# Transformer block with modulated norm: the content rows of the score operands, interleaved and copied in six pieces

## The edit

For each of the three kinds the rows of the two sides (stack[..., 0, :] from Q, stack[..., 1, :] from K) were copied together into 16 neighbouring partitions. Now each side has its own copy of 128 KB, and the kinds take turns over the 48 partitions: kind `part` has the rows 48 + part, 51 + part, and so on. The contraction sums the same products in another order of rows.

```diff
-    STACK_DMAS = 3
+    STACK_DMAS = 6
     STAGED = 16 * 6
     LOADED = 16 * STACK_DMAS
...
-        def content_part(g, part):
+        def content_part(g, part, side):
 
-            one, two = ((Q_HI, K_HI), (Q_HI, K_LO), (Q_LO, K_HI))[part]
-            at = CONTENT_AT + HD * part
-            return (stack[g][at:at + HD, :, :, :].rearrange("p j a s -> p (j a s)"),
-                    slice(J * HD * (g % 2), J * HD * (g % 2 + 1)), slice(one, two + 1, two - one))
+            which = ((Q_HI, K_HI), (Q_HI, K_LO), (Q_LO, K_HI))[part][side]
+            return (stack[g][CONTENT_AT + part:CONTENT_AT + 3 * HD:3, :, side, :],
+                    parts[J * HD * (g % 2):J * HD * (g % 2 + 1), g // 2, which, :])
...
                 for part in which:
-                    to, rows, columns = content_part(g, part)
-                    move(to, parts[rows, g // 2, columns, :], stack_loaded[g])
+                    for side in range(2):
+                        move(*content_part(g, part, side), stack_loaded[g])
...
                         act.wait_ge(lo_done, 2)
-                        to, rows, columns = content_part(0, 1)
-                        nc.scalar.dma_start(to.bitcast(f32), parts[rows, 0, columns, :].bitcast(f32)).then_inc(stack_loaded[0], 16)
+                        for side in range(2):
+                            to, source = content_part(0, 1, side)
+                            nc.scalar.dma_start(to.bitcast(f32), source.bitcast(f32)).then_inc(stack_loaded[0], 16)
```

## What the kernel has to compute

```python
h = _layernorm(x) * (1 + ca) + sa
x = x + ga * attn(h)            # below
h = _layernorm(x) * (1 + cb) + sb
x = x + gb * ffn(h)             # silu(h W1') * (h W3'), Walsh-Hadamard transform, W2'

# attn:
kv_latent = x @ w_kv_down
k_c = (kv_latent @ w_kv_up_k).reshape(b, s, HEADS, HEAD_DIM)
v_c = (kv_latent @ w_kv_up_v).reshape(b, s, HEADS, HEAD_DIM)
q_c = (x @ w_q_down @ w_q_up).reshape(b, s, HEADS, HEAD_DIM)
k = jnp.concatenate([k_c, apply_rope(x @ w_k_rope)], axis=-1)   # rotary part shared by the heads
q = jnp.concatenate([q_c, apply_rope(x @ w_q_rope)], axis=-1)
scores = jnp.einsum('bqhd,bkhd->bhqk', q, k) * scale
attn = jax.nn.softmax(scores, axis=-1)
out = jnp.einsum('bhqk,bkhd->bqhd', attn, v_c) @ w_out
```

## The kernel as it stood

| | |
|---|---|
| median of 3 runs | 837.79 us (836.51 to 838.44) |
| profiled execution, its own time | 842.96 us |
| span of the profile | 841.1 us |
| granted TensorE clock, mean | 0.974 |
| PE busy | 801.7 us (95%) |
| VectorE, ScalarE, GpSimd busy | 519.1, 457.8, 385.6 us |
| DMA packets | 40529, 52.99 MB |
| share of 16 DMA engines, SyncE's queue | 36.6% |
| stack<-parts | 95 issues on SyncE's queue, 1 on ScalarE's, 256 KB each |

### Its profile

The page is one execution under the profiler, slowest core; times in us unless marked ns, Lnnn a source line. Parts: engine busy times, 40 slices in busy tenths (PEclk is TensorE's granted clock), DMA queues, the critical chain, the costliest instruction groups (busy, mean ns, idle before and its releaser), DMA issues.

```text
span 841.1 us, 12425 instructions
## 1 busy us (share of the span) xinstructions
PE 801.7 (95%) x4324; PEld 549.0 (65%) x4324; DVE 519.1 (62%) x926; ACT 457.8 (54%) x854; POOL 385.6 (46%) x299
## 2 busy tenths in 40 slices
PE   4689989999999999999999998998999999999997
PEld 4345545655655655655655654468898988989887
DVE  2768857868868878778778775574424334253332
ACT  3237667677677677687687685663234242342321
POOL 4263555575564575565566561435423424224111
PEclk9759989999999999999999999999999999999999
DMA  5760654664564664664544645110101001001000
GB/s 179 97 93 24 82 84 74 85 90 81 76 92 76 92 96 73 89 93 76 85 70 74 88 70 172 28 27 7 33 1 31 31 0 31 0 31 31 0 32 26
DMA packets 40529, 52.99 MB, mean 63 GB/s; under 512 B 12360, under 2 KB 23880, under 8 KB 40480
## 3 DMA queue, kind: packets, MB, share of 16 engines
q1 hardware_dynamic: 39984, 51.75, 36.6%
q10 hardware_dynamic: 496, 0.62, 0.5%
HBM read 16.39 MB, written 4.47 MB: 25 GB/s over the span
## 4 chain that ended last, share of the span: by engine, by line
PE 79%; DMA 10%; ACT 5%; DVE 2%; issue 1%; POOL 1%; SPq 1%; ACTq 0%; POOLq 0%; DVEq 0%
PE ps L501 28%; PE ps L617 14%; PE ps L527 12%; PE ps L609 11%; PE ps L677 11%; DMA stack<-neg_max 8%; ACT probs L754 2%; PE ps L507 1%; PE ps L562 1%; DMA stack<-parts 1%; DMA w_raw<-w2t 1%; ACT h_hi L700 1%; ACT neg_max L785 1%; DMA wmod_sb<-wmod 1%; DVE maxima L957 1%
## 5 line engine op out<-in xcount | busy, mean ns | idle before, releaser
L957 DVE TENSOR_REDUCE maxima<-ps 128x1 f32<-128x512 f32 x512 | 320.5, 682 | 105.6 <-PE ps L609 105.1
L754 ACT ACTIVATE probs<-ps 128x512 f32<-128x512 f32 x512 | 273.5, 607 | 123.8 <-PE ps L617 123.6
L617 PE MATMUL ps<-stack 97*128 97x512 f32 x512 | 218.9, 431 | 12.9 <-DMA stack<-neg_max 11.8
L609 PE MATMUL ps<-stack 96*128 96x512 f32 x512 | 210.0, 417 | 6.1 <-DMA stack<-parts 5.2
L617 PEld LDWEIGHTS ps<-stack 97*128 97x128 f32 x512 | 97.6, 192 | 148.0 <-ACT probs L754 59.4
L527 PE MATMUL ps<-probs,v_ones 128*32 128x512 f32 x1024 | 138.1, 612 | 0.0
L804 ACT ACTIVATE silu_sb<-ps 128x512 f32<-128x512 f32 x64 | 38.2, 597 | 165.6 <-PE ps L501 165.6
L1084 POOL CAST stack<-rope_rows 48x4096 fp32r<-48x4096 f32 (+1 forms) x32 | 113.0, 3544 | 19.8 <-DMA rope_rows<-r_hi 19.6
L609 PEld LDWEIGHTS ps<-stack 96*128 96x128 f32 x512 | 100.4, 197 | 29.0 <-DVE maxima L957 7.4
L1006 DVE TENSOR_TENSOR hid<-ps,silu_sb 128x512 f32<-128x512 f32 x64 | 44.2, 691 | 93.4 <-PE ps L501 86.7
L1061 POOL TENSOR_TENSOR h_lo<-h_raw,h_hi 128x512 fp32r<-128x512 f32 x32 | 40.7, 1283 | 89.3 <-ACT h_hi L700 89.0
(11 more groups left out here) (112 smaller groups left out, 998.7 us busy)
## 6 DMA issues: line engine op xcount, KB each, us to landing
stack<-parts SPq DMA_DIRECT2D x95, 256.0 KB, 7.3
x<-x_in SPq DMA_DIRECT2D x8, 512.0 KB, 8.8
attn<-pv_sb SPq DMA_DIRECT2D x32, 128.0 KB
inv<-inv_dram SPq DMA_DIRECT2D x16, 256.0 KB
out<-x SPq DMA_DIRECT2D x7, 512.0 KB, 3.1
gate_now<-gates_dram SPq DMA_DIRECT2D x16, 128.0 KB, 4.1
wmod_sb<-wmod SPq DMA_DIRECT2D x1, 1024.0 KB, 10.3
w_raw<-w3t SPq DMA_DIRECT2D x1, 1024.0 KB, 6.3
```

Of the source, the lines that this page charges most:

```text
L609: nc.tensor.matmul(ps[:, MAXB + max_turn[at], :], stack[mg][0:MROW, j, 0, qt * P:(qt + 1) * P], stack[mg][0:MROW, j, 1, :], start=True, st ...
L617: nc.tensor.matmul(ps[:, SCB + sc_turn[at], :], stack[g][0:MROW + 1, j, 1, kt * P:(kt + 1) * P], stack[g][0:MROW + 1, j, 0, :], start=True ...
L754: nc.scalar.activation(probs[:, s % 2, j, :], ps[:, SCB + sc_turn[J * s + j], :], ACT.Exp, scale=SCALE).then_inc(exp_done, 1)
L957: nc.vector.tensor_reduce(out=maxima[mg % 2][:, qt, j:j + 1], in_=ps[:, MAXB + max_turn[at], :], axis=AX.X, op=ALU.max).then_inc(max_free, 1)
```

## Forecast, written ahead of the run

The prediction took TensorE as the bound, its matmuls busy for 95% of the span. Steady passes at 0 us, start and waits for the maxima together at -0.5 us: 837.8 - 0.5 = 837.3 us, range 834.3 to 840.7.

## On the chip

New time over old: 0.9765, so faster.

The changed kernel takes 818.05 us (median of 4 runs, 817.11 to 819.98) against 838.12 us (4 runs, 836.51 to 839.24): ratio 0.9765, interval 0.9741 to 0.9789. The profiled execution of the kernel before took 842.96 us, 4.8 us over its median, and that of the changed kernel 819.98 us; so differences between the two traces add up to 23.1 us and not to 20.

The account below looks back on a forecast made before the run.

Parts of the forecast that it names:

- The load is off the path in a steady pass: Steady pass: three extra issues per group, 3.8 us instead of 1.9, fit gaps of 8 us and more; 0 us.
- A wait costs its own length: Score matmuls' waits for the maxima, counted as 11.8 us in eleven pieces; change put at 0 within 2 us.
- The start: First load, 8.53 us: issues 1.2 us later against a shorter transfer, at most 4.9 us won; with the maxima's waits, -0.5 us.
- The way to slower: First load delayed the full 1.2 us, pieces ahead of the maxima lengthen waits about 1.5 us: 840.5 us; slower 0.25.

## Looking back

### Why the prediction was wrong

The main cause of the gain: the content rows are written by DMAs that are quick when the sixteen rows of a copy are spread over the partitions, and slow when they are neighbours. With neighbouring rows full DMA engines moved 104 to 125 GB/s, with rows three apart 214 to 216 GB/s. Three copies with interleaved rows took 819.10 us; six copies with neighbouring rows took 838.36 us, as good as the kernel before (840.41 us beside them). The number of copies is worth about 2 us, which is hardly clear of the noise (ratio 0.9972, interval 0.9945 to 0.9998); the rows are worth the rest: about 11 us in the sequences after the first, where the slow loads held up small transfers that TensorE waits for, and about 8 us in the first.

The Trainium skill's page "SBUF — State Buffer", section "Door 1: The DMA port swizzle", says that DMA bandwidth depends on how many of 16 ports the partitions reach. By its formula rows 48 to 63, 64 to 79 and 80 to 95 lie on 4 ports each and rows 48, 51, ... 93 on 12; its figure for 4 ports is about 109 GB/s. The 104 GB/s measured in one stretch with neighbouring rows agree; the 125 of another are above that figure, which a copy to one set of 4 ports that overlaps the next copy, to another set, could explain, but no run shows that. For the spread rows the page bears on the packets: where two rows of a copy share a port, 2 KB would take 151 ns (an estimate, 2 x 2048 B / 27.2 GB/s), and three interleaved copies showed a median of 140 ns. By the same figure four rows on a port, as with neighbours, would make it 301 ns (an estimate), and six copies to neighbouring rows showed 314 ns in a stretch with a load under way. That it is the port and not another effect of neighbouring rows was not tried apart.

Point by point:

- **The load is off the path in a steady pass, so 0 us.** Right for TensorE's waits on the load itself, wrong for the kernel. The step that failed is that a transfer off the path was priced only by who waits for it. The loads held the same DMA engines as the 8 KB of maxima that the score matmuls need. Before, such a transfer took 4.8 to 6.8 us in the chain of waits, 6.76 us at 110 us; after the change none is in the chain. The prediction had the row of it, 11.8 us of waits of the score matmuls for the maxima (stack<-neg_max), named the sharing, and put its change at 0 within 2 us, without a reason. These waits fell to nothing.
- **A wait costs its own length.** That price was too small too. At the end of the wait of 2.3 us at 117 us the granted clock fell to half (0.50, 1.2 GHz) and stayed there for 6.8 us; the two cost 5.4 us together. The same happened after a wait of 1.65 us at 519 us for the load of the weights w2t, which took 7.4 us to land before and 5.7 after: half clock for 3.4 us. The Trainium skill's page "TensorE: Matmul & The Clock Gate", section "Part 1: The HAM clock gate", has the clock halve when the engine stands idle; the trace agrees for the waits of 1.65 and 2.3 us. But not each wait is followed by it: after one of 1.79 us at 507 us in the same trace the clock stayed at 1.00. In one other place the clock fell in the kernel before (582 us, feed-forward part, behind a wait of 2.1 us) and not in the changed one, which has the same wait. That is worth about 1.7 us and is not put down to the change.
- **The start: 1.2 us of extra issues against a shorter transfer, -0.5 us in all, and 4.9 us at most.** The right two terms, but the second was mis-sized. The transfer fell from 8.53 to 3.92 us and the first max tile came 3.06 us earlier, extra issues included. (TensorE did not stand for the whole 8.53 us, as the prediction has it: it worked up to 30.0 us and waited 5.2.) The prediction also ended the start there. The loads of the other groups and the first maxima follow, and the first score matmul came 7.0 us earlier (48.73 against 55.73 us), with no wait for these maxima where it had waited 3.9 us. With quick rows in the first sequence alone the kernel took 830.06 us, 8.3 us below the same six copies with all rows neighbouring; its runs went from 827.19 to 834.56 us.
- **The later sequences.** The other 11 us. With neighbouring rows again for one of the four head groups, in the sequences after the first (42 of 192 copies), the kernel took 825.42 us: TensorE waited 2.86 us for the maxima at 109 us and the clock fell behind it, as in the kernel before. With that load moved behind the maxima in the slow kernel the step at 110 us took 13.96 us instead of 19.40, and yet the whole became slower, 848.45 us. The load met the next transfer of maxima (7.47 us) and, later, that of the softmax sums (8 KB, 8.83 us), for which TensorE stood still for 3.88 us, with half clock behind. So short loads bring the gain, and this other order of slow ones did not.
- **The way to slower** (more pieces in front of the maxima lengthen their transfer). More pieces did not lengthen the waits: with six copies and neighbouring rows TensorE waited 8.8 us for the maxima, and 11.8 us with three.

The page held the hint. A queue with 36.6% of 16 engines' time for 51.75 MB, a stretch with a DMA share of 1.07 at only 125 GB/s, and 8% of the chain in a transfer of 8 KB mean engines that are full without moving much.

The last sequence's 5.4 us split in two at the 31st marker (515.03 against 496.76 us): 2.1 us before it, where the wait of 1.79 us for the maxima stands, and 3.3 us behind it, with the wait of 1.65 us for w2t and its 3.4 us of half clock. TensorE waited for w2t (1.1 to 2.0 us) in the four kernels measured with all later loads slow, and in none of the four others.

What stays open is one run. With two kinds over 32 partitions and the third in sixteen neighbouring ones the kernel took 825.49 us, though its waits for the maxima were down to 1.0 us, in place of none. Its profiled execution was the fastest of its runs (822.05 us), so its trace does not show where the others lost their time.

### What to carry to other kernels

For a DMA into few partitions, look at which rows one copy writes: sixteen rows three apart went in at about twice the rate of sixteen neighbours, and where the rows are summed over, as in a contraction, their order is free. A bulk transfer "off the critical path" must be priced by the small, urgent transfers on the same engines, and by the half clock that can follow when TensorE stands waiting for one. A DMA share near 1 at a low GB/s in the same stretch is the sign to look for.

### What the runs showed of the hardware that was not expected

- Writes to 16 neighbouring partitions: 104 to 125 GB/s with all 16 engines busy. The same bytes to 16 partitions three apart: 214 to 216 GB/s. A 2 KB packet took about 314 ns in such a load with neighbouring rows and about 150 ns with rows two apart, when the engines were full; with rows two or three apart it took 84 ns where the copies came only 0.62 us apart and nothing stood ahead of them.
- 8 KB on ScalarE's queue took up to 7.5 us while SyncE's queue was full of slow writes; a queue of its own gave it no way past. On SyncE's own queue 8 KB took 8.8 us.
- After the first 60 us the traces have five waits of TensorE of 2.3 to 3.9 us, and each had 3.4 to 6.8 us at half clock behind them. Of those of 1.6 to 2.1 us some had (1.65 us at 519 us in the kernel before), and some had not (1.79 us at 507 us in the same trace, 2.12 us at 559 us in the changed kernel).
